# Three convex lines in TensorE's chain instead of four, a pair summed by a transfer, four concave pairs, and minus half the gelu added by a transfer

## What was changed

The chain has two links (lines 0 to 2). Convex lines 3 and 4 are a pair added up by VectorE as before; lines 5 and 6 are a pair whose relu piece and line piece are summed by a transfer of GpSimd's queue; line 7 is a line piece. The concave side has four pairs, with offsets relative to that of the first (`rel`). ScalarE makes 8 pieces per tile instead of 9, and one new activation, minus half the gelu plus the first concave offset (`half`), which a transfer adds to `f_cvx` ahead of the concave side; `end_sub` is gone. The add of the gated product is issued one tile later. The ring of pieces has 8 places instead of 6. The SBUF tables `xrel` and `shift` are new.

```diff
-CHAIN = 3
-X0 = 5
-C0, C1 = 1, 3
+CHAIN = 2
+X0 = 4
+XB = 6
+C0 = 1
...
-        self.rel = sb("rel", [P, FT])
+        self.rel = sb("rel", [P, FT, NP // 2 - 1])
+        self.xrel = sb("xrel", [P, FT, 2])
+        self.shift = sb("shift", [P, FT])
...
-                    dve.tensor_tensor(s.rel[:], coef[:, 3, :, C1], coef[:, 3, :, C0], ALU.subtract).then_inc(tables_done, 1)
+                    pairs = s.NP // 2 - 1
+                    dve.tensor_tensor(s.rel[:], coef[:, 3, :, C0 + 2::2], coef[:, 3, :, C0:C0 + 1].to_broadcast([P, FT, pairs]),
+                                      ALU.subtract).then_inc(tables_done, 1)
+                    for k, p in enumerate((CHAIN, XB)):
+                        dve.tensor_tensor(s.xrel[:, :, k:k + 1], coef[:, 1, :, p:p + 1], coef[:, 1, :, X0:X0 + 1], ALU.subtract)\
+                            .then_inc(tables_done, 1)
+                    dve.tensor_copy(s.shift[:], coef[:, 3, :, C0]).then_inc(tables_done, 1)
...
-    ORDER = ("x_pair", "c_pair", "c_pair2", "c_merge2", "x_6", "c_4", "x_chain", "end_sub", "c_5", "end_mul",
-             "x_7", "c_6", "c_7")
+    ORDER = ("c_0", "x_pair", "c_1", "c_merge1", "c_2", "x_chain", "c_merge2", "x_7", "x_sum", "c_3", "c_merge3", "end_mul")
     TILE_STEPS = len(ORDER)
-    ENDS = 2
+    ENDS = 1
...
-    USED = ("x_pair", "c_pair", "c_merge2", "x_6", "c_4", "c_5", "x_7", "c_6", "c_7")
+    USED = ("x_pair", "c_0", "x_sum", "x_sum", "c_merge1", "c_merge2", "x_7", "c_merge3")
     PIECES = len(USED)
-    AR = 6
+    SUM, LINE = 2, 3
+    AR = 8
...
+        half = sb("f_half", [P, 2, W])
...
+                def tile_before(i, f, k):
+
+                    n = i * FT + f - k
+                    return n // FT, n % FT
+
+                def add_line(i, f):
+
+                    n = i * FT + f
+
+                    pool.wait_ge(piece_done, n * PIECES + LINE + 1)
+                    pool.dma_start(piece[:, SUM], piece[:, LINE], accum_op=ALU.add).then_inc(paired[f % 2], 16)
+
+                def add_half(i, f):
+
+                    n = i * FT + f
+                    pool.wait_ge(alu_done, done(i, f, "x_sum"))
+                    pool.wait_ge(half_done, n + 1)
+                    pool.dma_start(cvx[:, f % 2], half[:, f % 2], accum_op=ALU.add).then_inc(halved[f % 2], 16)
+
+                def add_concave(i, f):
+
+                    n = i * FT + f
+                    pool.wait_ge(alu_done, done(i, f, "c_merge3"))
+                    pool.wait_ge(halved[f % 2], n // 2 * 16 + 16)
+                    pool.dma_start(cvx[:, f % 2], ccv[:, f % 2], accum_op=ALU.add).then_inc(summed[f % 2], 16)
+
                 for i in range(NI):
                     for f in range(FT):
-                        if i > 0 or f > 0:
-                            add_last(i - (f == 0), (f - 1) % FT)
-                        if i == NI - 1 and f == FT - 1:
-                            break
-
-                        pool.wait_ge(alu_done, done(i, f, "c_7"))
-                        pool.dma_start(cvx[:, f % 2], ccv[:, f % 2], accum_op=ALU.add).then_inc(summed[f % 2], 16)
-                        if f == 0 and i > 0:
+                        n = i * FT + f
+                        add_line(i, f)
+                        if n >= 1:
+                            add_concave(*tile_before(i, f, 1))
+                        if n >= 2:
+                            add_last(*tile_before(i, f, 2))
+                        if f == 1 and i > 0:
                             add_bias(i - 1)
+                        if n < NI * FT - 1:
+                            add_half(i, f)
+                add_last(NI - 1, FT - 2)
...
-                        halves = range(NB // 2), range(NB // 2, NB)
-                        for m in range(CHAIN):
-                            link(i, f, m)
-                            if m < CHAIN - 1:
-                                if first:
-                                    product(0, wg, 0, 0, 0, halves[m], fresh=True)
-                                else:
-                                    product_ahead(i, f, par, 0, halves[m])
+                        link(i, f, 0)
+                        if first:
+                            product(0, wg, 0, 0, 0, fresh=True)
+                        else:
+                            product_ahead(i, f, par, 0)
+                        link(i, f, 1)
                         if first:
                             product_ahead(i, f, par, 0)
                         product_ahead(i, f, par, 1)
...
+                        def minus_half():
+
+                            if n == NI * FT - 1:
+                                return
+
+                            act.wait_ge(h_read, gelu_read(i, f))
+                            if n >= 2:
+
+                                act.wait_ge(halved[f % 2], n // 2 * 16)
+                            act.activation(half[:, f % 2], cl[:, par, f], ACT.Identity, bias=s.shift[:, f:f + 1], scale=-0.5)\
+                                .then_inc(half_done, 1)
+
...
 
                             act.wait_ge(h_ready, 1)
                             gate_of(0, 0)
                             product_ahead(i, f, h, par, 0)
                             begin_next()
-                            line(8, 1, 7)
+                            relu(7, 1, C0 + 5)
                             product_ahead(i, f, h, par, 1)
+                            minus_half()
                             continue
                         relu(0, 0, X0 - 1)
                         relu(1, 1, C0 - 1)
+                        relu(2, 0, XB - 1)
+                        line(3, 0, XB)
                         link(1)
-                        relu(2, 1, C1 - 1)
-                        line(3, 0, 6)
-                        link(2)
-                        line(4, 1, 4)
+                        relu(4, 1, C0 + 1)
+                        relu(5, 1, C0 + 3)
                         product_ahead(i, f, h, par, 0)
-                        line(5, 1, 5)
                         line(6, 0, 7)
-                        line(7, 1, 6)
+                        relu(7, 1, C0 + 5)
+                        minus_half()
                         begin_next()
                         product_ahead(i, f, h, par, 1)
-                        line(8, 1, 7)
 
...
-                def end(i, f, h, par, k):
-
-                    x, g = cvx[:, f % 2], cl[:, par, f]
-                    if k == 0:
-
-                        dve.wait_ge(summed[f % 2], h * (2 * ADDS) + par * ADDS + f // 2 * 16 + 16)
-                        dve.wait_ge(h_read, gelu_read(i, f))
-                        dve.scalar_tensor_tensor(x, g, -0.5, x, ALU.mult, ALU.add).then_inc(alu_done, 1)
-                    else:
-
-                        dve.wait_ge(alu_done, done(i, f + 1, "end_sub") if f < FT - 1 else done(i + 1, 0, "end_sub"))
-                        g = gate[:, f % GR]
-                        dve.scalar_tensor_tensor(g, g, 1.0, x, ALU.add, ALU.mult).then_inc(alu_done, 1)
+                def end(i, f, h, par):
+
+
+                    dve.wait_ge(summed[f % 2], h * (2 * ADDS) + par * ADDS + f // 2 * 16 + 16)
+                    g = gate[:, f % GR]
+                    dve.scalar_tensor_tensor(g, g, 1.0, cvx[:, f % 2], ALU.add, ALU.mult).then_inc(alu_done, 1)
...
-                        def end_before(k):
+                        def end_before():
 
                             if f > 0:
-                                end(i, f - 1, h, par, k)
+                                end(i, f - 1, h, par)
                             elif not is0(i):
-                                end(i - 1, FT - 1, h - 1 + par, 1 - par, k)
-
-                        xs, cs = x, ccv[:, f % 2]
-                        dve.scalar_tensor_tensor(xs, ti, slope(0, X0), take(0), ALU.mult, ALU.add)\
-                            .then_inc(alu_done, 1)
+                                end(i - 1, FT - 1, h - 1 + par, 1 - par)
+
+                        def pair(k, side, p, op, name):
+
+                            dve.scalar_tensor_tensor(take(k), ti, slope(side, p), take(k), ALU.mult, op).then_inc(alu_done, 1)
+                            after(name)
+                            return piece[:, k % AR]
+
+                        xs, cs, rel = x, ccv[:, f % 2], s.rel
                         dve.scalar_tensor_tensor(cs, ti, slope(1, C0), take(1), ALU.mult, ALU.subtract)\
                             .then_inc(alu_done, 1)
-                        pair = take(2)
-                        dve.scalar_tensor_tensor(pair, ti, slope(1, C1), pair, ALU.mult, ALU.subtract)\
+                        first_piece = take(0)
+
+                        dve.wait_ge(alu_done, (i * FT + f) * TILE_STEPS)
+                        dve.scalar_tensor_tensor(xs, ti, slope(0, X0), first_piece, ALU.mult, ALU.add)\
                             .then_inc(alu_done, 1)
-                        after("c_pair2")
```

(50 more changed lines are left out.)

## What the kernel has to compute

```python
def _L0_ffn_ref(x, Wt, bt, sl_cvx, of_cvx, sl_ccv, of_ccv, alpha, Wc, bc, Wg, bg, Wd, bd):
    B, S, D_MODEL, FFN, P = (8, 4096, 256, 1024, 8)
...
    s = jax.nn.sigmoid(alpha)

    def blk_fn(xx):
        t = jnp.max(xx[:, None, :] + Wt[None, :, :], axis=-1) + bt
        z = t[:, :, None]
        cvx = jnp.max(z * sl_cvx[None] + of_cvx[None], axis=-1)
        ccv = jnp.min(z * sl_ccv[None] + of_ccv[None], axis=-1)
        return s * cvx + (1.0 - s) * ccv
    trop = jax.lax.map(blk_fn, xb).reshape(T, FFN)
    classical = jax.nn.gelu(xf @ Wc + bc, approximate=False)
    g = jax.nn.sigmoid(xf @ Wg + bg)
    fused = g * trop + (1.0 - g) * classical
    out = fused @ Wd + bd
    return out.reshape(Bx, Sx, D)

# x is 64 x 256 x 256, adj 64 x 256 x 256, FFN width 1024, 8 lines a side
x = x + _L0_gnn_ref(_layernorm(x, axis=-1), adj, ...)
x = x + _L0_ffn_ref(_layernorm(x, axis=-1), ...)
```

## Baseline

| | |
|---|---|
| median of three runs | 1971.08 us |
| profiled execution, its time / span of its slowest core | 1979.84 / 1978.0 us |
| last stage, about | 1700 to 1978 us |
| 1780 to 1820 us: busy PE / DVE / ACT | 37.17 / 39.83 / 40.00 of 40 us |
| 1860 to 1900 us: busy PE / DVE / ACT | 38.58 / 39.83 / 38.71 of 40 us |
| granted TensorE clock, 1720 to 1960 us | 1.00 |
| software queue, 1690 to 1978 us | 17.83 MB, 33.3% of 16 engines |
| gated product to gelu (`f_cl<-f_gate`), issue to landing | 4.5 us |
| starts of two VectorE operations, L1929 and L1931 | 1801.43, 1802.57 us |

### Profiler output for the unedited kernel

How to read it: one execution, slowest core, us unless ns; L and a number is a source line. 1 busy time by engine, 2 the same in 40 slices (tenths; PEclk the granted TensorE clock), 3 DMA queues, 4 the chain that set the end, 5 groups by cost and what they waited for, 6 DMA issues and landing times. The chain is left out here.

```text
span 1978.0 us, 22988 instructions; the slowest of 8 cores (1951.9 to 1978.0 us)
## 1 busy us (share of the span) xinstructions
PE 1780.6 (90%) x7094; PEld 712.5 (36%) x7094; DVE 1825.9 (92%) x1875; ACT 1750.5 (88%) x1990; POOL 1472.1 (74%) x1429
## 2 busy tenths in 40 slices
PE   5878689999999999999889997999998999889999
PEld 3667422222222222223222222333323344244456
DVE  6898589999999999999999996889988999799998
ACT  3555489999999999999989997999989999599995
POOL 5666298999989999999999996899988897011111
PEclk8999799999999999999999998999999999899999
DMA  6234689999989999999999899988899988544646
GB/s 138 69 110 96 185 268 293 323 325 310 290 286 348 315 320 330 312 297 317 292 325 311 311 268 214 243 292 265 257 252 294 320 293 283 170 99 92 143 85 139
DMA packets 222299, 488.69 MB, mean 247 GB/s; under 512 B 40160, under 2 KB 110176, under 8 KB 222032
## 3 DMA queue, kind: packets, MB, share of 16 engines
q1 hardware_dynamic: 215776, 469.39, 75.7%
q0 software_dynamic: 6400, 17.83, 4.8%
HBM read 151.92 MB, written 22.28 MB: 88 GB/s over the span
## 5 line engine op out<-in xcount | busy, mean ns | idle before, releaser
L1433 ACT ACTIVATE t_achain<-t_achain 128x1024 f32<-128x1024 f32 (+1 forms) x1530 | 1382.9, 1012 | 61.6 <-PE t_achain L1381 56.4
L1453 DVE SCALAR_TENSOR_TENSOR t_vchain<-row,cut,t_vchain 128x1024 f32<-128x1024 f32 (+2 forms) x908 | 993.9, 1157 | 44.5 <-DMA row<-t_hub 26.6
L1381 PE MATMUL t_achain<-xop,awt 128*128 128x512 bf16 (+1 forms) x3072 | 935.5, 380 | 20.7 <-PEq L384 3.8
L1381 PE MATMUL t_vchain<-xop,vwt 128*128 128x512 bf16 (+2 forms) x2560 | 776.0, 362 | 89.0 <-DVE t_vchain L1453 72.1
L1364 POOL TENSOR_TENSOR t_grun<-t_grun,t_grow 128x1432 f32<-128x1432 f32 x255 | 756.1, 2965 | 87.5 <-DMA t_grow<-dx_scratch 53.4
L1369 POOL TENSOR_SCALAR t_grun<-t_grun,wt 128x358 f32<-128x358 f32 x1020 | 552.7, 559 | 26.0
L1453 DVE SCALAR_TENSOR_TENSOR t_vchain<-f_t,cut,t_vchain 128x1024 f32<-128x1024 f32 (+2 forms) x362 | 398.3, 1156 | 28.0 <-DMA f_t<-t_hub 23.7
L1381 PEld LDWEIGHTS t_vchain<-xop,vwt 128*128 128x128 bf16 x2560 | 223.6, 98 | 538.9 <-DVE t_vchain L1453 345.0
L1381 PEld LDWEIGHTS t_achain<-xop,awt 128*128 128x128 bf16 x3072 | 220.2, 98 | 487.6 <-ACT t_achain L1433 390.8
L1620 POOL DMA_DIRECT2D f_cl<-f_gate x15 | 12.9, 858 | 169.1 <-DVE f_gate L1876 169.1
L1806 ACT ACTIVATE f_piece<-f_t,coef 128x1024 f32<-128x1024 f32 x96 | 115.2, 1235 | 0.0
(11 more groups left out here) (134 smaller groups left out, 1054.8 us busy)
## 6 DMA issues: line engine op xcount, KB each, us to landing
row<-t_hub SPq DMA_DIRECT2D x275, 512.0 KB, 6.9
f_t<-t_hub SPq DMA_DIRECT2D x109, 512.0 KB, 6.8
t_hub<-dx_scratch SPq DMA_DIRECT2D x96, 512.0 KB, 6.8
t_grow<-dx_scratch SPq DMA_DIRECT2D x256, 179.0 KB, 6.7
row<-t_hub SPq DMA_DIRECT2D x92, 382.5 KB, 5.8
row<-t_hub SPq DMA_DIRECT2D x91, 333.0 KB, 5.3
f_t<-t_hub SPq DMA_DIRECT2D x36, 382.5 KB, 5.8
f_t<-t_hub SPq DMA_DIRECT2D x37, 333.0 KB, 5.1
```

Source lines behind the costliest of these rows:

```text
L1381: mm = pe.matmul(chain[:, lo:hi], weights, xop[:, u * HALF // UNIT, begin + lo:begin + hi], start=first, stop=True, skip_group_check=True)
L1433: act.activation(chain, chain, ACT.Relu).then_inc(a_relued, 1)
L1453: dve.scalar_tensor_tensor(chain, x, cut, chain, ALU.max, ALU.max).then_inc(v_maxed, 1)
```

## Expected

ScalarE and VectorE bound the last stage's early tiles, TensorE the late ones, VectorE after the change. Savings of 8 us early and about 5 to 6 us late, tail unchanged, gave about -13 us: 1958 us, range 1950 to 1971.

## Timing with the edit

Change in run time: +0.74%.

The change made the kernel slower: 1985.71 us against 1971.08 us, a ratio of 1.0074 with a 95% interval of 1.0057 to 1.0092. The profiled execution took 1982.37 us, with a span of 1980.5 us on its slowest core (core 6).

The account below looks back on a forecast made before the run.

Parts of the forecast that it names:

- Engine sums of about 14.6 us per early tile: Last stage, per feature tile: ScalarE about 14.4 us, VectorE and TensorE about 14.6 us, where a tile took 15.43 us.
- Late tiles of about 15 us: Last six tiles of the last stage: about 15 us each from 16.33, saving about 5 to 6 us together.
- A saving of 8 us in ten early tiles: Last stage: ten tiles at ScalarE's and VectorE's pace save 0.8 us each.
- With 3 to 4 us of slack before `end_mul`: Software queue, last stage: four adds per tile should still fit into 14.6 us, with this slack left.
- The tail "stays as long": End of last stage: gated product's add comes later, but TensorE's last products were its own backlog before; no added time.
- The rival named: Last stage's queue: four adds in series at 4.5 us, 18 us per tile, about 2010 us; slower had chance 0.13.
- The stage forecast: Last stage: early tiles save 8 us, the last six about 5 to 6 us, tail unchanged; together about -13 us.

## Afterwards

### Why the prediction was wrong

The forecast was 1958 us with 0.80 for faster; the kernel took 1985.71 us, a ratio of 1.0074 (1.0057 to 1.0092).

The main cause: TensorE takes its work in order, and in most tiles a down product multiplies the gelu tile of two tiles before. With the change, the gated product that a transfer adds into that tile landed after TensorE had reached it. TensorE stood 32.3 us in eight waits on the core with the longest span, and the chain link behind the down product, ScalarE's relu and VectorE's steps stood with it. The kernel before had no such wait on any core. Letting TensorE take the same down products one tile later, with every sum and every transfer kept, shortened the last stage from 283.5 to 273.5 us and tiles 1 to 9 from 147.3 to 134.7 us (means of eight cores). On one chip the change alone gave a ratio of 1.0064 (1.0027 to 1.0100), and the version with the late operands mostly out of the way (down products one tile later, the last bias add first, the youngest operand last in the end part) 0.9979 (0.9944 to 1.0014).

- Engine sums of about 14.6 us per early tile, from 15.43: right. Where nothing waited they were seen: with the down products later, tiles 3 to 7 took 14.60 us each on one core.
- Late tiles of about 15 us instead of 16.3: right. Tiles 10 to 14 took 75.1 us, 15.0 us each, against 79.8 us before.
- A saving of 8 us in ten early tiles: wrong by its sign. Nine of them (tiles 1 to 9) became 8.5 us longer (138.8 to 147.3 us). With the down products later they were 4.1 us shorter than before (134.7 us), still less than the 0.8 us a tile of the forecast: tile 1 took 16.6 us instead of 15.5 with ScalarE busy throughout, and tile 8 took 15.8 us because two adds came late for VectorE.
- "With 3 to 4 us of slack before `end_mul`", the VectorE step that makes the gated product: this is the step that failed. The slack was worked out for VectorE, the reader of the concave add, and there it held: VectorE had no wait for that add. The other reader of the queue, TensorE, was left out of the early tiles and its wait put at nothing. In the stall that was followed in the trace, the gated product had had 8.5 us of spare time in front of TensorE before. It lost 3.5 us because `end_mul` moved from tenth of 13 steps to last of 12, 1.9 us because its add is issued behind the concave add, which waits for the add of minus half the gelu, 3.7 us because it shares the DMA engines with two adds issued just ahead (8.2 instead of 4.5 us), and 2.8 us because TensorE asks sooner (one link of 1.72 us less is part of that; the rest was not taken apart). 12.0 us gone from 8.5 leaves a wait of 3.5 us; the trace has 3.57.
- The tail "stays as long": wrong. It was 47.0 us instead of 37.3. In tile 14 TensorE waited 7.3 us for the operand, which took 11.4 us to land, and the 16 matmuls behind it took 6.2 us at a lower clock (3.6 us at full clock). The bias add behind the last gated product, where VectorE waited 6.9 us, was not the cause: issued first, in the kernel with the down products later, it left the stage at 273.4 against 273.5 us.
- The rival named, four adds one behind the other at 18 us per tile and 2010 us: right that the queue is where the loss comes from, wrong in its price and its place. Three adds issued together took 10.3 us from the first issue to the last landing, 3.4 us each and not 4.5, so four still fit into a tile: with all four, tiles 3 to 7 ran at 14.60 us once TensorE asked later, though the DMA engines were 0.90 busy. What hurt was the group in front of the gated product, not the total. Leaving out the add of minus half the gelu, which has all but landed when that group starts, shortened the stage by only 3.3 us; issuing the gated product ahead of the concave side, with no add left out, shortened it by 7.5 us.

What is shown is that reading the gated product one tile later takes back 10.0 of the 12.7 us by which the stage grew. The stage forecast (13 us less than 270.8 us) was still missed by 15.7 us in that run, and the traces say where most of that lies: the end part was 8.4 us longer than before, one stretch with a wait of 5.3 us took 19.2 us instead of 15.4, and tiles 1 and 8 lie 2.0 and 1.2 us over 14.6. Left open is how much the change is worth without any late operand: with the down products later, the bias add first and the youngest operand last, one wait of about 5 us in tile 9 and on four cores one of 2 to 3 us in the end part were left, and the granted clock of 0.87 to 0.92 in the late tiles hid the rest. The change with `end_mul` back at its old place was not run.

### What to carry to other kernels

When a result passes through a queue of transfers, list each reader of each transfer and write down its spare time: when the source is ready, when the issue comes, what stands ahead in the queue, and when the reader asks. A change that speeds the reader up, moves the source later and adds transfers ahead takes from the same spare time three times, and here 8.5 us were not enough. What counts is the group that is in flight when the transfer is issued, more than the queue's average over the stage. An engine that works in order should read its youngest operand as late as its schedule allows; moving the down products by one tile added no operation and took back 10 of 12.7 us.

### What the runs showed of the hardware

The same 512 KB add landed 4.5 us after its issue with little else of its queue in flight (the half add after the change, the gated product before). Of three adds issued close together (within 2.1 us in the group followed above) the medians were 7.1 us for the first, 7.8 us for the second and 9.7 us for the third, up to 11.4 us; the first is slowed too. In one such group the sixteen DMA engines were busy for 0.93 of the time between the last issue and the last landing. The software queue's share over the whole stage, 62.2% (33.3% before), shows nothing of this.

A wait of 3.6 to 6.0 us in front of eight down matmuls was followed by 1.2 GHz: they took 3.45 to 3.78 us instead of 1.89, so a wait cost up to another 1.9 us. Behind a wait of 0.7 us they took 1.99 us at a granted clock of 1.00. And TensorE busy without a gap did not keep a clock of 1.00 in every run: 60 us out of 60 busy went with a granted clock of 0.87 on one chip, and with 1.00 in the kernel before on its chip and, on most cores, in the kernel with the down products later on another. Whether the chip or something else decides this, no run tells.
